# Second attention of a decoder block: where the two halves of a head's output are written

## The chip, the cores and the metric

One core of one Trainium2 chip runs the whole program. The metric is the device time of one execution in microseconds (us), lower is better; given is the median of three runs. Engines are named as in the profile: PE is TensorE, PEld its weight loads, DVE is VectorE, ACT is ScalarE, POOL is GpSimd, SP is SyncE.

## The reference

Four batch elements of 512 rows x 512 features pass through one decoder block: a first attention (32 heads of 16), a selective state-space model on a context (16 states, 512 channels, 512 steps), and a third layer with a causal attention of 16 heads of 128 and a mixture of four experts. The change lies in that causal attention:

```python
q = (h @ wq + bq).reshape(b, s, H, HD).transpose(0, 2, 1, 3)
...
v = (h @ wv + bv).reshape(b, s, H, HD).transpose(0, 2, 1, 3)
...
probs = jax.nn.softmax(scores.astype(jnp.float32), axis=-1).astype(q.dtype)
out = jnp.einsum('bhqk,bhkd->bhqd', probs, v)
out = out.transpose(0, 2, 1, 3).reshape(b, s, H * HD)
return out @ wo + bo
```

## The kernel before

Precision is kept by splitting each float32 operand of a large product into two bf16 halves, high = bf16(x) and low = bf16(x - high); a product then takes three bf16 matmuls (`pe3`, L369 to L371: high x high, high x low, low x high). A head's output is one such operand: `op` holds the two halves for a group of four heads (`G2 = 4`), in one buffer only.

The program is a call of `run` by batch element. In each, every engine has its own instruction stream, and the engines meet only in semaphores. Each stream is strictly in order, so its place in the code is its place in time. The second attention is a loop over `STEPS = 19` steps (s = 0 to 18), software-pipelined over heads: in step s TensorE projects query and key of head s (L705), forms the output of head s - 3 (`values`, L758, PSUM bank 7), transposes the probabilities of head s - 2 (`turn`, L733) and forms the scores of head s - 1 (`scores`, L744). Steps 0, 4, 8 and 12 also project the values of four heads (L711 to L717), steps 7, 11, 15 and 18 also apply the output projection to the last four heads (`project_out`, L772, which waits for `o_lo`, and `project_out_last`, L783). Query, key and output projections share two PSUM banks (ring A), so each of these units needs the bank of the unit two before to be drained.

In the first three batch elements (b = 0, 1, 2) the state-space scan of the next batch element runs beside the attention on the other engines; in the fourth nothing does. Per step with two scan units the streams hold, in this order:

- VectorE (L1759 to L1787): the reciprocal of a softmax sum (L1630), two rope parts of three instructions (L1639, L1644), the first scan and its product (L1614, L1622), the row maxima (L1654), the second scan and product. Steps 7, 8, 11 and 12 have one unit. Steps with an output projection add four sums to `hid` (L1661). Step 17 ends with statistics of the next input, and step 18 has its norm (L1559 to L1570), which the transposes of TensorE (L671) wait for.
- ScalarE (L1216 to L1263): normalising (L1162), decays for the scan (L1132), the copy of a head's output, the copies of the transposed probabilities (L1247), the exponentials (L1257). Behind step 17 comes the root of the next norm (`inv_root`, L1036), ahead of the head copy of step 18.
- GpSimd (L1452 to L1469): for each unit a sum of products (`add_product`, L1407) and an input (L1420), then two rope sums (L1460), then the low half of the head. After step 18 come the last two sums of products (L1468, L1469).

For a head's output ScalarE first copies bank 7 with its bias to the float32 tile `of` (L1232), which frees the bank (`o_free_head`), and then casts `of` to the high half (L1237, `o_hi`); GpSimd subtracts the high half from `of` to give the low half (L1465, `o_lo`). For the first head of a group the high half waits until the last output projection has read `op` (L1236).

Of the kernel before, what the change touches and what calls it, by code (L numbers as in the profile page):

```python
# [24 lines left out]
ACT = mybir.ActivationFunctionType  # L25
# [158 lines left out]
b_full b_free o_full o_free_norm on_done o_free_head ln_stats ln_guess ln_rows ht_hi ht_lo next_hi  # L184
# [22 lines left out]
def build(nc, x, ctx_t, w_qkv, w_out, in_w, xp_w, dt_w, params, bias_rows, be2, chunks, ident, causal,  # L207
          rope, out):
    with ExitStack() as ctx:
# [73 lines left out]
        of, at = carve(at, [S])  # L283
# [134 lines left out]
        def run(b, scan_beside, nxt, front, alone=False):  # L418
# [74 lines left out]
            with nc.Block() as block:  # L493
# [138 lines left out]
                def _(pe):  # L632
# [21 lines left out]
                    def bank_m():  # L654

                        before = M.n - len(m_banks)
                        if M.n == 0:
                            pe.wait_ge(s_["o_free_head"], H2)
                            pe.wait_ge(s_["b_free"], 2 * H2)
                        if before >= 0:  # L660
                            kind, e, i = m_order[before]
                            pe.wait_ge(s_["g_free" if kind == "in" else "y_free"], KC * e + i + 1)
                        return m_bank_at(m_order[M.n])
# [94 lines left out]
                    def values(h):  # L758
                        if h:
                            pe.wait_ge(s_["o_free_head"], h)  # L760
# [271 lines left out]
                def _(act):  # L1032
# [180 lines left out]
                    if attend:  # L1213
                        if scan_beside:
                            load_state(0)
                        for s in range(STEPS):  # L1216
# [10 lines left out]
                            if s >= 3:  # L1227
                                h = s - 3
                                act.wait_ge(s_["o_full"], h + 1)
                                if h:  # L1230
                                    act.wait_ge(s_["o_lo"], h)
                                nc.scalar.activation(of, PS[:, 7], ACT.Identity,  # L1232
                                                     bias=col("bv2", h)).then_inc(s_["o_free_head"], 1)
                                act.wait_ge(s_["o_free_head"], h + 1)
                                if h >= G2 and h % G2 == 0:
                                    act.wait_ge(s_["a_full"], a_pos["wo", h // G2 - 1, T - 1] + 1)  # L1236
                                nc.scalar.activation(op[:, 0, h % G2], of, ACT.Copy).then_inc(s_["o_hi"], 1)  # L1237
# [135 lines left out]
                def _(pool):  # L1373
# [77 lines left out]
                    if attend:  # L1451
                        for s in range(STEPS):  # L1452
# [9 lines left out]
                            if s >= 3:  # L1462
                                h = s - 3
                                pool.wait_ge(s_["o_hi"], h + 1)
                                nc.gpsimd.tensor_tensor(op[:, 1, h % G2], of, op[:, 0, h % G2],  # L1465
                                                        ALU.subtract).then_inc(s_["o_lo"], 1)
# [43 lines left out]
                def _(dve):  # L1510
# [136 lines left out]

                    def row_maxima(h):
# [106 lines left out]
                    if attend:  # L1755
# [3 lines left out]
                        for s in range(STEPS):  # L1759
# [9 lines left out]
                            if units:  # L1769
                                scan(units.pop(0))  # L1770
                            if s in WO_STEP and s < H2:
                                add_out(WO_STEP[s], 3)
# [244 lines left out]
```

## Time and profile before

| | before |
|---|---|
| median of three runs | 2952.52 us (2950.86 to 2958.27) |
| the profiled execution | 2954.48 us, of which the span of the trace is 2952.7 |
| TensorE busy | 2269.2 us (77%) |
| VectorE busy | 1766.4 us (60%) |
| ScalarE busy | 1346.6 us (46%) |
| GpSimd busy | 1257.1 us (43%) |
| granted TensorE clock, mean | 0.884 of 2.4 GHz |

A page of the profile gives busy time by engine, the span in slices, and groups of like instructions by line with the mean duration of one and what ended the idle time before them. The trace behind it can be asked for one line's instructions, for a timeline, and for busy time by stretch.
### The profile page before, as it was taken

What the parts mean: (1) busy time and instruction counts of PE and PEld (TensorE: products, weight loads), DVE (VectorE), ACT (ScalarE), POOL (GpSimd) and SP (SyncE); (2) the same over time, 40 slices, a digit from 0 to 9 for tenths busy, and PEclk for the clock granted to TensorE, in tenths of its full rate; (3) what the DMA queues carried; (4) which work ended last, traced back from release to release, by engine and by line L of the source; (5) the groups of instructions that cost most, each with busy time, mean ns of one, the idle gap of its engine ahead of it and who ended that gap; (6) DMA issues with size and microseconds to landing.
All of it is one profiled execution on the core that took longest, in us unless ns stands there. A gap on an engine that the chain in (4) does not pass through costs nothing. (4 is left out here: it accounts for less than half of the span.)

```text
span 2952.7 us, 28285 instructions
## 1 busy us (share of the span) xinstructions
PE 2269.2 (77%) x9770; PEld 1008.9 (34%) x9936; DVE 1766.4 (60%) x2500; ACT 1346.6 (46%) x2276; POOL 1257.1 (43%) x648
## 2 busy tenths in 40 slices
PE   2455876788767985788867887688858887699979
PEld 0111113344442322344433223344434222344444
DVE  3795747866765736866664645786674662543431
ACT  3423765544533555444542455454543354244432
POOL 0565553976822012876742011696672111221221
PEclk8796877899978997899978998799978898899979
DMA  2229862222232111322214112322215002211211
GB/s 85 57 59 312 288 206 102 73 73 79 72 66 72 19 59 46 116 72 79 72 42 89 40 37 58 103 72 79 79 43 109 30 12 72 75 58 58 67 45 57
DMA packets 72316, 238.46 MB, mean 81 GB/s; under 512 B 10400, under 2 KB 26272, under 8 KB 52464
## 3 DMA queue, kind: packets, MB, share of 16 engines
q1 hardware_dynamic: 46832, 152.76, 17.4%
q10 hardware_dynamic: 25344, 83.90, 8.9%
q8 instruction: 80, 1.31, 0.2%
q14 instruction: 60, 0.49, 0.1%
HBM read 190.35 MB, written 41.68 MB: 79 GB/s over the span
## 5 line engine op out<-in xcount | busy, mean ns | idle before, releaser
L1890 DVE TENSOR_REDUCE nm<-PS 128x1 f32<-128x512 f32 x512 | 333.1, 682 | 209.1 <-PE PS L937 206.5
L1420 POOL TENSOR_TENSOR region<-region 128x1024 f32<-128x1024 f32 x128 | 358.5, 2808 | 120.8 <-DMA region<-xd_d 107.9
L1460 POOL TENSOR_TENSOR region<-region 128x512 f32<-128x512 f32 x128 | 238.9, 1874 | 283.3 <-DVE region L1644 283.3
L1329 ACT ACTIVATE region<-PS 128x1024 f32<-128x1024 f32 x256 | 257.8, 1023 | 191.9 <-PE PS L948 189.6
L369 PE MATMUL PS<-ht,pair 128*128 128x512 bf16 x708 | 280.0, 395 | 46.2 <-ACT region L1170 23.4
L370 PE MATMUL PS<-ht,pair 128*128 128x512 bf16 x763 | 300.8, 394 | 6.8 <-DVE hid L1725 2.8
L371 PE MATMUL PS<-ht,pair 128*128 128x512 bf16 x761 | 298.5, 392 | 0.3
L1614 DVE TENSOR_TENSOR_SCAN region<-region 128x1024 f32<-128x1024 f32 x96 | 279.2, 2908 | 20.9 <-ACT region L1132 19.7
L1407 POOL TENSOR_TENSOR ys<-ys,region 128x1024 f32<-128x1024 f32 x96 | 250.2, 2608 | 13.5 <-DVE region L1622 13.5
L948 PE MATMUL PS<-region 99*128 99x512 bf16 x512 | 197.9, 407 | 61.4 <-ACT region L1329 56.2
L937 PE MATMUL PS<-region 96*128 96x512 bf16 x512 | 213.2, 422 | 39.0 <-DVE nm L1890 23.9
L740 PE MATMUL PS<-identf,region 128*128 128x128 f32 x640 | 113.5, 295 | 151.0 <-ACT region L1247 78.7
L369 PE MATMUL PS<-pair,region 128*128 128x512 bf16 x482 | 188.0, 390 | 21.2 <-ACT region L1170 12.0
L370 PE MATMUL PS<-pair,region 128*128 128x512 bf16 x509 | 197.6, 388 | 5.6 <-DVE region L1525 3.5
L1644 DVE SCALAR_TENSOR_TENSOR region<-PS,par,ropet 64x512 f32<-64x512 f32 x256 | 191.9, 750 | 8.3
L1639 DVE SCALAR_TENSOR_TENSOR region<-PS,par,ropet 128x512 f32<-128x512 f32 x128 | 95.1, 743 | 169.8 <-PE PS L371 169.1
L371 PE MATMUL PS<-pair,region 128*128 128x512 bf16 x499 | 192.8, 386 | 0.2
L1428 POOL TENSOR_TENSOR region<-region 128x512 bf16<-128x512 f32 x32 | 37.8, 1182 | 355.0 <-ACT region L1310 355.0
L752 PE MATMUL PS<-region 128*128 128x128 f32 (+3 forms) x512 | 179.7, 474 | 0.0
L1435 POOL TENSOR_TENSOR region<-region 128x512 bf16<-128x512 f32 x64 | 74.7, 1189 | 238.6 <-ACT region L1187 238.5
L1654 DVE TENSOR_REDUCE nmx<-PS 128x1 f32<-128x128 f32 (+3 forms) x256 | 110.6, 484 | 108.3 <-PE PS L754 108.2
L1247 ACT ACTIVATE region<-PS 128x512 f32<-128x512 f32 (+1 forms) x192 | 100.1, 521 | 157.1 <-PE PS L740 157.1
(221 smaller groups left out, 4351.7 us busy)
## 6 DMA issues: line engine op xcount, KB each, us to landing
pair<-pair_d SPq DMA_DIRECT2D x96, 1024.0 KB, 4.9
region<-xd_d ACTq DMA_DIRECT2D x128, 256.0 KB, 3.8
pair_d<-pair ACTq DMA_DIRECT2D x24, 1024.0 KB, 4.9
region<-stk_d SPq DMA_DIRECT2D x120, 128.0 KB, 5.3
pair<-chunks ACTq DMA_DIRECT2D x12, 1024.0 KB, 7.6
stk_d<-region SPq DMA_DIRECT2D x20, 384.0 KB, 3.2
hid<-chunks ACTq DMA_DIRECT2D x6, 1024.0 KB, 7.9
region<-chunks ACTq DMA_DIRECT2D x6, 1024.0 KB, 8.3
```

The lines of the kernel that those rows point to most:

```text
L369: nc.tensor.matmul(dst, l(0), r(0), start=start, stop=False)
L370: nc.tensor.matmul(dst, l(0), r(1), start=False, stop=False)
L371: return nc.tensor.matmul(dst, l(1), r(0), start=False, stop=stop)
L937: nc.tensor.matmul(dst, qstack(c)[0:KM, h, P * t:P * (t + 1)], kst[0:KM, (HPC * c + h) // R1], start=True, stop=True).then_inc(*A.one())
L948: last = nc.tensor.matmul(dst[:, r], kst[0:KM + 3, g, P * kt:P * (kt + 1)], qstack(c)[0:KM + 3, R1 * g + 2 * r2 + r - HPC * c], start=True ...
L1329: nc.scalar.activation(pt1[:, n % 2, q - 1:q + 1], src, ACT.Exp, scale=SCALE1).then_inc(*Bf.one())
L1407: nc.gpsimd.tensor_tensor(y, y, bx_at(i), ALU.add).then_inc(s_["y_acc"], 1)
L1420: nc.gpsimd.tensor_tensor(bx_at(i), du[:, NE * u:NE * (u + 1)], bb[:, s % 2].unsqueeze(1).to_broadcast([P, NE, S]), ALU.mult).then_inc(s_[ ...
L1460: nc.gpsimd.tensor_tensor(halves(qr[:, s % 2, w]), halves(rp[:, w]), rother[w], ALU.add).then_inc(s_["rope_f"], 1)
L1614: nc.vector.tensor_tensor_scan(flat, da_at(i % 2).rearrange("p e n -> p (e n)"), flat, 0.0, ALU.mult, ALU.add).then_inc(*own.one())
L1644: nc.vector.scalar_tensor_tensor(rother[w][a:a + half], halves(src)[z:z + half], bias[z:z + half], halves(ropet[:, 1])[z:z + half], ALU.ad ...
L1890: nc.vector.tensor_reduce(nm1[:, c % 2, i:i + 1], src, AX.X, ALU.max, negate=True).then_inc(*Af.one())
```

## The change

ScalarE writes the high half straight from PSUM, with the bias added in the same instruction; the float32 tile `of` and L1232's semaphore `o_free_head` are gone. The low half is formed by VectorE from PSUM: (bank 7 + bias) - high half. It stands in VectorE's stream behind the first scan unit of a step, after the third sum of an output projection and ahead of the fourth. TensorE may overwrite bank 7 once `o_lo` has risen. GpSimd's L1465 is gone. The space of `of` is left empty, so that no other tile moves.

```diff
@@ TensorE
                         if M.n == 0:
-                            pe.wait_ge(s_["o_free_head"], H2)
+                            pe.wait_ge(s_["o_lo"], H2)
...
                         if h:
-                            pe.wait_ge(s_["o_free_head"], h)
+                            pe.wait_ge(s_["o_lo"], h)
@@ ScalarE
                                 act.wait_ge(s_["o_full"], h + 1)
-                                if h:
-                                    act.wait_ge(s_["o_lo"], h)
-                                nc.scalar.activation(of, PS[:, 7], ACT.Identity,
-                                                     bias=col("bv2", h)).then_inc(s_["o_free_head"], 1)
-                                act.wait_ge(s_["o_free_head"], h + 1)
                                 if h >= G2 and h % G2 == 0:
                                     act.wait_ge(s_["a_full"], a_pos["wo", h // G2 - 1, T - 1] + 1)
-                                nc.scalar.activation(op[:, 0, h % G2], of, ACT.Copy).then_inc(s_["o_hi"], 1)
+                                nc.scalar.activation(op[:, 0, h % G2], PS[:, 7], ACT.Identity,
+                                                     bias=col("bv2", h)).then_inc(s_["o_hi"], 1)
@@ GpSimd
-                            if s >= 3:
-                                h = s - 3
-                                pool.wait_ge(s_["o_hi"], h + 1)
-                                nc.gpsimd.tensor_tensor(op[:, 1, h % G2], of, op[:, 0, h % G2],
-                                                        ALU.subtract).then_inc(s_["o_lo"], 1)
@@ VectorE
+                    def out_lo(h):
+
+                        dve.wait_ge(s_["o_hi"], h + 1)
+                        nc.vector.scalar_tensor_tensor(op[:, 1, h % G2], PS[:, 7], col("bv2", h), op[:, 0, h % G2],
+                                                       ALU.add, ALU.subtract).then_inc(s_["o_lo"], 1)
...
                             if units:
                                 scan(units.pop(0))
+                            if s >= 3:
+                                out_lo(s - 3)
                             if s in WO_STEP and s < H2:
                                 add_out(WO_STEP[s], 3)
```

## Rows read from the trace of the kernel before

**Rows 1.** The page, costliest groups: line, engine, operation | busy us, mean ns

```profile
L1614 DVE TENSOR_TENSOR_SCAN region<-region 128x1024 f32<-128x1024 f32 x96 | 279.2, 2908 | 20.9 <-ACT region L1132 19.7
```

**Rows 2.** Busy time by stretch: us, each engine's busy time (count), TensorE's clock, DMA

```profile
core 0: us, PE busy (x) PEld busy (x) DVE busy (x) ACT busy (x) POOL busy (x), PEclk, DMA share, GB/s
498.00:860.00 362.00, 291.23 (x1307) 150.91 (x1330) 261.48 (x300) 176.35 (x385) 258.34 (x114) 0.92 0.22 73
586.20:600.11 13.91, 13.08 (x64) 7.18 (x64) 13.65 (x16) 9.59 (x22) 13.61 (x6) 1.00 0.38 113
693.70:716.00 22.30, 19.14 (x90) 9.62 (x90) 12.53 (x19) 8.45 (x20) 11.64 (x7) 1.00 0.27 95
769.88:794.34 24.46, 20.40 (x85) 10.21 (x86) 15.89 (x21) 9.67 (x22) 17.08 (x9) 0.93 0.31 108
2560.00:2842.00 282.00, 254.11 (x1177) 133.26 (x1197) 114.28 (x198) 118.63 (x289) 57.54 (x47) 0.99 0.17 59
```

**Rows 3.** One line's instructions: duration in ns least/median/most, first and last start

```profile
L1232 ACT ACTIVATE region<-PS,par x64: 662/680/690, 548.8 to 2828.4; 128x512 f32<-128x512 f32 x64
...
L1237 ACT ACTIVATE region<-region x64: 629/630/633, 549.5 to 2829.1; 128x512 bf16<-128x512 f32 x64
...
L1644 DVE SCALAR_TENSOR_TENSOR region<-PS,par,ropet x256: 744/750/757, 499.7 to 2793.3; 64x512 f32<-64x512 f32 x128
...
L1614 DVE TENSOR_TENSOR_SCAN region<-region x96: 2280/2754/4493, 506.4 to 2197.2; 128x1024 f32<-128x1024 f32 x96
...
L1407 POOL TENSOR_TENSOR ys<-ys,region x96: 2342/2352/4340, 510.0 to 2210.4; 128x1024 f32<-128x1024 f32 x96
```

**Rows 4.** Timeline of VectorE: start us, us, line; in brackets idle before, releaser

```profile
596.15 2.79 DVE L1614 TENSOR_TENSOR_SCAN region<-region 128x1024 f32<-128x1024 f32 x1
...
615.60 1.53 DVE L1644 SCALAR_TENSOR_TENSOR region<-PS,par,ropet 64x512 f32<-64x512 f32 x2
...
673.98 3.88 DVE L1614 TENSOR_TENSOR_SCAN region<-region 128x1024 f32<-128x1024 f32 x1
...
812.72 4.47 DVE L1614 TENSOR_TENSOR_SCAN region<-region 128x1024 f32<-128x1024 f32 x1 [3.28 <-ACT region L1132]
```

**Rows 5.** Timeline of GpSimd, steps 5 and 6

```profile
591.19 4.48 POOL L1460 TENSOR_TENSOR region<-region 128x512 f32<-128x512 f32 x2
...
595.63 1.16 POOL L1465 TENSOR_TENSOR region<-region 128x512 bf16<-128x512 f32 x1
...
596.75 4.34 POOL L1407 TENSOR_TENSOR ys<-ys,region 128x1024 f32<-128x1024 f32 x1
...
614.62 1.15 POOL L1465 TENSOR_TENSOR region<-region 128x512 bf16<-128x512 f32 x1
```

**Rows 6.** Timeline of TensorE at the start of steps 7, 11 and 15

```profile
615.87 0.59 PE L369 MATMUL PS<-pair,region 128*128 128x512 bf16 x1 [2.71 <-issue]
...
619.97 0.38 PE L369 MATMUL PS<-ht,pair 128*128 128x512 bf16 x1
...
696.12 0.39 PE L369 MATMUL PS<-ht,pair 128*128 128x512 bf16 x1 [1.55 <-DVE region L1644]
...
772.30 0.39 PE L369 MATMUL PS<-ht,pair 128*128 128x512 bf16 x1 [2.90 <-DVE region L1644]
```

**Rows 7.** Timeline of all engines at the seam behind the first attention

```profile
826.57 0.67 ACT L1232 ACTIVATE region<-PS,par 128x512 f32<-128x512 f32 x1
...
827.56 6.81 DVE L1570 TENSOR_SCALAR region<-xt,xbmv,xrs 128x512 f32<-128x512 f32 x4
...
829.09 5.00 POOL L1407 TENSOR_TENSOR ys<-ys,region 128x1024 f32<-128x1024 f32 x2
...
834.51 0.87 PE L671 MATMUL PS<-identf,region 128*128 128x128 f32 x3 [11.49 <-DVE region L1570]
...
857.43 1.91 DVE L1570 TENSOR_SCALAR region<-hid,hbmv,hrs 128x512 f32<-128x512 f32 x4
```

**Rows 8.** Timeline of VectorE in a light step of the fourth attention

```profile
2640.02 0.62 DVE L1654 TENSOR_REDUCE nmx<-PS 128x1 f32<-128x128 f32 x2 [1.10 <-PE PS L754]
```

More of the change, by code:

```diff
@@ L183 @@
 stk_in2 kst_in m_in0 m_in1 ot_in ctx_in dtw_in xd_out b_in0 b_in1 c_in0 c_in1 c_there y_out a_full a_free
-b_full b_free o_full o_free_norm on_done o_free_head ln_stats ln_guess ln_rows ht_hi ht_lo next_hi
+b_full b_free o_full o_free_norm on_done  ln_stats ln_guess ln_rows ht_hi ht_lo next_hi
 bias_in ch_hi ch_lo pair_out0 pair_out1 pair_in0 pair_in1 pair_in2 pair_in3
@@ L282, in build @@
         pt, at = carve(at, [PT_COLS])
-        of, at = carve(at, [S])
+        at += S
         op0 = at
```

## The prediction

> **What bounds the kernel now.** I first looked for the stretches that the change touches. Four of them are a second attention; busy time by stretch [rows 2] gives the first and the fourth (the second and third repeat the first step by step). In the first, VectorE is busy for 261 of 362 us and GpSimd for 258; in the fourth, which has no scan beside it, they have 114 and 58 of 282 us. The reader is to see that the share alone decides nothing: in the step from 586.20 to 600.11 VectorE is busy 13.65 and GpSimd 13.61 of 13.91 us, while the step from 693.70 to 716.00 is a TensorE step, with 19.14 of 22.30 and VectorE idle for almost half. I call the stretch between two reciprocals (L1630) step s, as the loop does. Steps 3, 5, 6, 9, 10, 13, 14, 16 and 17 of each attention with a scan are VectorE's; steps 4, 7, 8, 11, 12 and 15 are TensorE's.
>
> Next I read why VectorE and GpSimd are both full. A scan (L1614) takes 2.28 us at the least and 4.49 at the most, 2.75 in the median, and the sum of products (L1407) 2.35 or up to 4.34 [rows 3]; over 96 scans the mean is 2.91 [rows 1], so 96 x 0.63 = 60 us are waits inside scans. The timelines show for what: the scan at 596.15 takes 2.79 and ends at 598.94, and the L1465 that was running ended at 595.63 + 1.16 = 596.79; the L1407 behind it, from 596.75, takes 4.34, that is 2.3 us from the end of the scan [rows 4, 5]. A scan and a GpSimd operation never overlap; whoever comes second waits for the whole of the first. L1644, which reads PSUM and one SBUF tensor, stays at 744 to 757 ns in 256 instances beside the same GpSimd work [rows 3]: that form does not wait.
>
> The Trainium skill (SBUF — State Buffer, "SBUF: two separate sides") says the same as a rule: VectorE with two SBUF inputs and GpSimd share a port pair by an exclusive lock, held for the whole instruction. Those rows agree.
>
> **The change part by part.** (a) ScalarE. 64 pairs of L1232 (0.68) and L1237 (0.63) [rows 3] become 64 of one form that reads PSUM and writes bf16; I take L1232's 0.68, with 0.63 as the lower bound. ScalarE thus loses 0.63 us a head, 40 us in all. In VectorE's steps it waits for VectorE anyway, in TensorE's steps TensorE's order decides; I count zero, and what it triggers stands under (d).
>
> (b) GpSimd loses 64 L1465 of 1.16 us [rows 5]. Three uses of that time count: (c), (d), (e).
>
> (c) VectorE gets 64 operations that read PSUM, a bias column and one SBUF tensor. The nearest row is L1644, 0.75; bounds 0.68 (L1232's size on ScalarE) and 0.78. They can't meet the lock, by the row of L1644. Queued behind each are the row maxima of the same step, the second scan and the next reciprocal, for which ScalarE's normalising and then TensorE's transposes wait. Their own wait, for the high half, is met early (the scan and product ahead of them end later), but for steps 7, 11, 15 and 18. In 7, 11 and 15 ScalarE writes only when the last output projection has read the buffer; that delays the first maxima by about 1 us, and the second pair waits for TensorE anyway. Zero.
>
> In TensorE's steps and in the whole fourth attention the 0.75 us fits in VectorE's idle time. There the maxima at 2640.02 come after 1.10 us of idle [rows 8]; high half at about 2639.5 plus 0.75 puts them 0.3 us late, and TensorE's next pair of scores comes later still. Zero; without that cover it would be 16 x 0.3 = 5 us.
>
> In VectorE's nine steps there is no cover, and what decides is where the scan then meets GpSimd. Step 5: the maxima end, and the scan arrives, at 596.15 + 0.77 = 596.92. GpSimd ends its rope sums at 591.19 + 4.48 = 595.67 and, with L1465 gone, starts L1407 at 595.63 and holds the lock to 597.98. The scan now waits 1.06 instead of 0.51: the step grows by 1.3. Worked on in the same way, step 6 grows by another 1.3 and step 3 by 1.35. In step 9 it goes the other way: before, the scan at 673.98 took 3.88 [rows 4], 1.6 of it behind the L1407 that L1465 had pushed back; now L1407 starts 0.8 earlier, the scan arrives 0.77 later, and the step shrinks by 0.8; step 10 then grows by 1.25, so +0.5 for the two. Steps 13 and 14 repeat this. Steps 16 and 17: the scan at 812.72 waits 2.2 us now [rows 4]; there the L1465s are gone and the two steps give +0.1 or -2.0, as the scan comes 0.05 us before or after a GpSimd operation; I take -0.9.
>
> (d) The start of steps 7, 11 and 15. TensorE's projection at 615.87 waited 2.71 us [rows 6] for the L1465 of 614.62 + 1.15 [rows 5]. VectorE now delivers it at about 611.3. But the next unit needs the bank that L1644 drains after the reciprocal, which is how steps 11 and 15 start (idle of 1.55 and 2.90 behind L1644) [rows 6]. In step 7 L1644 frees this bank at 615.60 + 1.53 = 617.1 [rows 4], and 2.65 later, at 619.8, after the change; the unit itself began at 619.97 [rows 6], behind the late projection: the gain of the earlier low half is eaten by steps 5 and 6. The idle time only moves and grows, and the clock with it: step 11, idle 1.55, keeps 1.00 and takes 22.30; step 15, idle 2.90, falls to 0.93 and takes 24.46 [rows 2], of which 0.5 is its second scan. A fall costs 1.7. After the change the gap is about 3.5 in step 7 (which pays a fall already, in another place) and 3.4 in step 11. I take the 1.7 in both, and +0.4 in step 15. Steps 5 to 7 then give +1.6 to +2.4, taken as 2.0; 9 to 11 +0.5 + 1.7 = 2.2; 13 to 15 +0.5 + 0.4 = 0.9.
>
> (e) Step 18, the seam to the next batch element. The rows of the norm (L1570) take 6.81 us from 827.56, beside L1465 and, from 829.09, two L1407 that were queued behind it on GpSimd; the same four operations take 1.91 at 857.43, and TensorE waits for them to 834.51 [rows 7]. With L1465 gone, the two L1407 follow their scans and end near 825.5, so the rows take 1.9. Against it stands a new wait: VectorE's low half is ahead of the norm and waits for ScalarE's high half (826.57 + 0.68, behind ScalarE's own root) to 827.3, ends at 828.05, then come 0.8 us of small operations and 1.9 of rows: 830.8 instead of 834.37. -3.5, and TensorE's chain is last there.
>
> Sum for an attention with scan: 1.35 + 2.0 + 2.2 + 0.9 - 0.9 - 3.5 = +2.1 us; times 3 = +6.4; the fourth 0. The profiled execution took 2954.5 (a span of 2952.7), the median is 2952.5, 2 us lower. I put the sum on the median: 2959.
>
> **A rule that speaks against the change.** VectorE is full in nine steps of each such attention and gets more. The Trainium skill (Perfetto Trace Analysis, "Optimizing Scalar/DVE Operations") says that where VectorE is saturated, work may go to ScalarE or even GpSimd, with the reserve that the two share a port. The rows show both sides: 13.65 of 13.91 busy, and 0.5 us of that step is the lock. It is the first rival below.
>
> **The rivals.** 1. VectorE pays in full. It decides if the waits inside scans don't shrink anywhere while the clock falls at steps 7 and 11: 9 x 0.77 = 6.9, plus 2 x 1.7, plus one longer wait of about 0.8, less 3.5 = 7.6 an attention, +23: 2975. For it: steps 3, 5 and 6 above. Against it: step 9, 13 and 17. It begins where two of the four lucky meetings go the other way. Chance 0.22.
>
> 2. The lock relaxes. GpSimd has 1.16 us less in each step and finds itself ahead of VectorE, so that scans come between its operations: of the 20 us of waits in scans per attention some 10 go, against 6.9 paid, and 3.5 from the seam: -6.6 each, -20: 2933. For it: most of the 60 us. Against it: GpSimd's next L1407 simply moves up into the gap. Chance 0.15.
>
> 3. It all cancels because the clock doesn't fall at steps 7 and 11 (a gap of 3.4 us in a busy stretch might not do it): 2.1 - 3.4 = -1.3 an attention, -4: 2949. Chance 0.15.
>
> 4. The change holds bank 7 until the low half is out, and the next head's values wait for it. That would show as TensorE waiting for VectorE ahead of L767. The low half is out some 5 us ahead of it in every step that I followed; I give it no chance of its own.
>
> **How the numbers follow.** The forecast case, 2959 with its own range from 2951 to 2966, has 0.48. The range of 8 in 10 takes in rival 3 and most of the way to the other two: 2942 to 2973. A measurement of this kernel can tell about 0.3%, 8.9 us, from no change. Slower by more: rival 1 and 0.15 of the forecast case, 0.37. Faster by more: rival 2 and a little of rival 3, 0.18. Within: 0.45.
>
> **What would show it.** Right: a scan in step 5 that waits about 1 us, a shorter wait in step 9, L1570 at the seam down from 6.8 to about 1.9 us with TensorE's start 3.5 us sooner, step 11 at about 24 instead of 22.30 with a clock below 1.00, the fourth attention unchanged, L1644's new neighbour at 0.75 everywhere. Wrong: a new operation that is stretched beside GpSimd (then it does meet the lock), a fourth attention that is longer than before, or the L1407 pair still beside the norm. The forecast is most easily wrong in the meetings of scan and GpSimd, since each is decided by a few tenths of a us and is repeated three times alike.

## The result, and the profile after

| | before | after |
|---|---|---|
| median of six runs | 2956.2 us (2950.86 to 2967.35) | 2972.84 us (2967.05 to 2981.07) |
| ratio, with its 95% interval | | 1.0054 (1.003 to 1.0078) |
| span of the profiled execution | 2952.7 us | 2972.4 us |

The changed kernel is slower by some 16 us. The forecast was 2959, +6.4 over its own base: the sign came out as forecast, the size did not.

The page of the kernel after, its span, engines and costliest groups (line, engine, operation | busy us, mean ns | idle before it, what ended that):

```profile
span 2972.4 us, 28161 instructions
PE 2274.7 (77%) x9770; PEld 1009.0 (34%) x9936; DVE 1798.9 (61%) x2564; ACT 1307.7 (44%) x2212; POOL 1177.8 (40%) x584
...
L1605 DVE TENSOR_TENSOR_SCAN region<-region 128x1024 f32<-128x1024 f32 x96 | 279.8, 2915 | 20.9 <-ACT region L1132 19.7
L1403 POOL TENSOR_TENSOR ys<-ys,region 128x1024 f32<-128x1024 f32 x96 | 237.2, 2471 | 77.8 <-DVE region L1613 77.8
```

GpSimd has 79 us less than before, ScalarE 39 less, VectorE 32 more, and yet the kernel is longer. The group of the scans is the same as in [rows 1], 279.8 against 279.2 us: taking 64 instructions from GpSimd gave back nothing of the time that the scans wait for it. GpSimd's remaining work simply starts earlier and meets the scans elsewhere.

The lines concerned, with their durations in ns (least/median/most) and first and last start:

```profile
L1605 DVE TENSOR_TENSOR_SCAN region<-region x96: 2278/2593/4478, 509.9 to 2213.4; 128x1024 f32<-128x1024 f32 x96
...
L1403 POOL TENSOR_TENSOR ys<-ys,region x96: 2337/2348/4326, 513.5 to 2218.8; 128x1024 f32<-128x1024 f32 x96
...
L1232 ACT ACTIVATE region<-PS,par x64: 662/680/688, 552.3 to 2848.1; 128x512 bf16<-128x512 f32 x64
...
L1642 DVE SCALAR_TENSOR_TENSOR region<-PS,par,region x64: 743/746/752, 557.7 to 2848.8; 128x512 bf16<-128x512 f32 x64
```

ScalarE's one operation costs what the first of its two did [rows 3], and VectorE's new one is 0.75 us in every one of its 64 places.

**Step by step.** A step is the time from one reciprocal (L1630 before, L1621 after) to the next, read from VectorE's timeline. For the first attention with a scan, in us:

```
step            2     3     4     5     6     7     8     9    10
before      15.86 15.86 26.56 13.91 14.65 25.08 24.00 15.18 14.68
after       15.85 17.11 25.49 15.11 15.88 24.80 24.00 14.38 15.88

step           11    12    13    14    15    16   sum, 2 to 16
before      22.30 24.01 15.18 14.69 24.46 14.94   281.36
after       24.52 24.01 14.37 15.88 24.96 14.16   286.40
```

That is +5.0; the second and third attention give +4.5 (286.13 - 281.66) and +4.4 (286.09 - 281.65). The fourth, which has no scan, takes 241.87 us over these steps, against 241.89.

The other part is the seam. It begins with the reciprocal of step 17. In us behind it: the norm's statistics start at 12.54 before and 14.91 after; the norm's rows end at 25.09 (18.28 + 6.81) and 23.72 (21.81 + 1.91); the next norm, L1549 before and L1540 after, comes at 42.17 and 42.86. The three seams cost +0.69, +0.68 and +1.02. Together 13.9 + 2.4 = 16.3 us, beside 16.6 between the medians. The two profiled spans differ by more, 19.7 us, because the first reciprocal comes 3.5 us later in the trace of the kernel after, behind code that is the same in both. (It falls anywhere from 522.8 to 533.5 us in the traces of this study, so I compare steps and not instants.)

Busy time by stretch of the kernel after: steps 5, 11 and 15, which answer to [rows 2], and the stretch from the norm's rows to the next norm. Columns: us, each engine's busy time (count), TensorE's granted clock, DMA share, GB/s.

```profile
589.91:605.02 15.11, 14.28 (x67) 7.87 (x67) 14.85 (x17) 9.17 (x21) 14.66 (x6) 1.00 0.36 104
699.96:724.48 24.52, 20.49 (x85) 9.97 (x88) 13.10 (x19) 7.81 (x19) 9.97 (x5) 0.86 0.26 86
778.74:803.70 24.96, 20.80 (x85) 10.30 (x86) 16.54 (x21) 9.04 (x21) 12.82 (x7) 0.87 0.32 106
841.58:860.72 19.14, 17.88 (x73) 9.35 (x76) 8.38 (x17) 3.67 (x5) 0.00 (x0) 0.77 0.06 10
```

The same stretch of the kernel before:

```profile
834.37:851.45 17.08, 15.68 (x73) 8.75 (x76) 8.29 (x17) 3.65 (x5) 0.00 (x0) 0.91 0.06 12
```

Step 5 is still full on VectorE and GpSimd at once, and 1.2 us longer. Step 11 has lost its 1.00. The stretch behind the norm takes 2.06 us more with the same 73 matmuls, at a clock of 0.77 instead of 0.91.

VectorE's timeline of step 5 after, the operations that answer to [rows 4]:

```profile
598.27 0.74 DVE L1642 SCALAR_TENSOR_TENSOR region<-PS,par,region 128x512 bf16<-128x512 f32 x1
598.93 1.67 DVE L1651 TENSOR_REDUCE nmx<-PS 128x1 f32<-128x128 f32 x4
600.52 3.33 DVE L1605 TENSOR_TENSOR_SCAN region<-region 128x1024 f32<-128x1024 f32 x1
```

The scan takes 3.33, 1.05 over its least; 1.06 was forecast. TensorE's timeline, three starts that speak to the forecast:

```profile
623.33 0.61 PE L369 MATMUL PS<-ht,pair 128*128 128x512 bf16 x1 [5.02 <-DVE region L1635]
...
827.75 4.63 PE L767 MATMUL PS<-region 128*128 128x512 f32 x8 [1.07 <-DVE region L1642]
...
841.73 3.69 PE L671 MATMUL PS<-identf,region 128*128 128x128 f32 x16 [9.35 <-DVE region L1561]
```

The first is the gap at the start of step 7: 5.02 us, all in one piece now, and the first matmul behind it takes 0.61, that is 1.2 GHz, where 0.38 is 2.4 GHz. I had put it at 3.5 (and that of step 11 at 3.4). The second is the wait of the fourth rival, the values of the last head waiting for the low half; I had given it no chance. It is there in six places, two in each attention with a scan (0.46 and 1.08 us), 4.6 us in all; the statistics of the norm, which the seam waits for, come later than these values end (832.77 against 832.38). The third is the seam.

The seam in VectorE's timeline, from step 17's first scan on, after:

```profile
821.31 4.47 DVE L1605 TENSOR_TENSOR_SCAN region<-region 128x1024 f32<-128x1024 f32 x1 [3.28 <-ACT region L1132]
825.81 1.22 DVE L1613 TENSOR_TENSOR region<-region,PS 128x1024 f32<-128x1024 f32 x1
826.95 0.74 DVE L1642 SCALAR_TENSOR_TENSOR region<-PS,par,region 128x512 bf16<-128x512 f32 x1
827.61 3.99 DVE L1605 TENSOR_TENSOR_SCAN region<-region 128x1024 f32<-128x1024 f32 x1
...
832.77 2.46 DVE L1519 BATCH_NORM_STATS2 xbst<-xt 128x6 f32<-128x512 f32 x4
...
838.22 0.75 DVE L1642 SCALAR_TENSOR_TENSOR region<-PS,par,region 128x512 bf16<-128x512 f32 x1 [2.36 <-ACT region L1232]
...
839.67 1.91 DVE L1561 TENSOR_SCALAR region<-xt,xbmv,xrs 128x512 f32<-128x512 f32 x4
```

And in GpSimd's:

```profile
821.29 2.34 POOL L1416 TENSOR_TENSOR region<-region 128x1024 f32<-128x1024 f32 x1
827.11 2.34 POOL L1403 TENSOR_TENSOR ys<-ys,region 128x1024 f32<-128x1024 f32 x1 [3.48 <-DVE region L1613]
```

The first scan of step 17 arrives 0.02 us behind GpSimd's L1416 and waits 2.2 us for it, as it did before [rows 4]: this was the tie that I could not call, and it was lost. The second loses too, and that I had not looked at: L1403 is no longer held back by the low half in front of it, starts at 827.11 on the first scan's product, and the scan of 827.61 finds it running and takes 3.99. So the statistics start 2.37 us later behind the reciprocal. From there the seam goes as forecast: the rows of the norm take 1.91 instead of 6.81, although the low half ahead of them waits 2.36 us for ScalarE.

### The profile page after: what moved, and what is told of

Same layout as the page of the kernel before. It is cut to its first block and busy times, and to the rows that moved or that the text cites. A ratio compares the mean times of both kernels' runs of the same rounds, so it can differ in the third digit from the quotient of the medians.

```text
span 2972.4 us, 28161 instructions
## 1 busy us (share of the span) xinstructions
PE 2274.7 (77%) x9770; PEld 1009.0 (34%) x9936; DVE 1798.9 (61%) x2564; ACT 1307.7 (44%) x2212; POOL 1177.8 (40%) x584
## 5 line engine op out<-in xcount | busy, mean ns | idle before, releaser
L1416 POOL TENSOR_TENSOR region<-region 128x1024 f32<-128x1024 f32 x128 | 378.1, 2960 | 127.7 <-DMA region<-xd_d 114.8
L1456 POOL TENSOR_TENSOR region<-region 128x512 f32<-128x512 f32 x128 | 232.9, 1826 | 400.9 <-DVE region L1635 400.9
L1605 DVE TENSOR_TENSOR_SCAN region<-region 128x1024 f32<-128x1024 f32 x96 | 279.8, 2915 | 20.9 <-ACT region L1132 19.7
L1403 POOL TENSOR_TENSOR ys<-ys,region 128x1024 f32<-128x1024 f32 x96 | 237.2, 2471 | 77.8 <-DVE region L1613 77.8
L1630 DVE SCALAR_TENSOR_TENSOR region<-PS,par,ropet 128x512 f32<-128x512 f32 x128 | 95.1, 743 | 177.8 <-PE PS L371 177.1
L1162 ACT ACTIVATE region<-region,rc 128x128 f32<-128x128 f32 (+3 forms) x256 | 122.8, 550 | 95.2 <-DVE rc L1621 95.2
```

Of the source, the lines that this page charges most:

```text
L1403: nc.gpsimd.tensor_tensor(y, y, bx_at(i), ALU.add).then_inc(s_["y_acc"], 1)
L1416: nc.gpsimd.tensor_tensor(bx_at(i), du[:, NE * u:NE * (u + 1)], bb[:, s % 2].unsqueeze(1).to_broadcast([P, NE, S]), ALU.mult).then_inc(s_[ ...
L1456: nc.gpsimd.tensor_tensor(halves(qr[:, s % 2, w]), halves(rp[:, w]), rother[w], ALU.add).then_inc(s_["rope_f"], 1)
L1605: nc.vector.tensor_tensor_scan(flat, da_at(i % 2).rearrange("p e n -> p (e n)"), flat, 0.0, ALU.mult, ALU.add).then_inc(*own.one())
```

## The experiments

Three questions were open. Is it VectorE's 0.75 us that costs, or the order in which the shortened GpSimd queue meets the scans? Is the clock of the TensorE steps part of the cost? And what is the seam worth by itself?

**No low half at all.** TensorE waits for the high half only, at the output projection and wherever it waited for the low half before it wrote bank 7. VectorE sets the low halves to zero once, ahead of each attention.

```diff
 def out_lo(h):
-    dve.wait_ge(s_["o_hi"], h + 1)
-    nc.vector.scalar_tensor_tensor(op[:, 1, h % G2], PS[:, 7], col("bv2", h), op[:, 0, h % G2],
-                                   ALU.add, ALU.subtract).then_inc(s_["o_lo"], 1)
...
-                        pe.wait_ge(s_["o_lo"], G2 * (g + 1))
+                        pe.wait_ge(s_["o_hi"], G2 * (g + 1))
```

> The changed kernel without the low half: VectorE's 64 operations are left out (the low half of a head's output is zero), GpSimd's are absent as in the changed kernel, TensorE waits for the high half. It shows GpSimd's relief alone. Theory A (what a step costs is set by where a scan meets a GpSimd operation): the sum of products on GpSimd now starts right behind the rope sums and is ahead of the second scan with or without VectorE's operation, so steps 5, 6, 9 and 10 keep the changed kernel's 15.1, 15.9, 14.4 and 15.9 us although 0.77 us of VectorE's work is gone from each; the time falls only at the seam, by 1.4 us an attention, to about 2966. Theory B (VectorE pays for each operation): each of these steps is 0.77 us shorter than in the changed kernel (14.3, 15.1, 13.6, 15.1), 7 us an attention, about 2950.

Measured: 2954.19 us, 1.0006 times the kernel before (0.9993 to 1.0019). Step 5 in VectorE's timeline, then in GpSimd's, then as a stretch:

```profile
593.10 3.98 DVE L1605 TENSOR_TENSOR_SCAN region<-region 128x1024 f32<-128x1024 f32 x1
```

```profile
592.59 2.35 POOL L1403 TENSOR_TENSOR ys<-ys,region 128x1024 f32<-128x1024 f32 x1
```

```profile
583.16:598.26 15.10, 14.27 (x67) 7.86 (x67) 14.84 (x16) 8.96 (x21) 14.65 (x6) 1.00 0.31 104
```

This is the plainest result of the study. VectorE has the same operations in this step as before the change, and the step still takes 15.10 instead of 13.91: the scan arrives at 593.10, half a microsecond behind an L1403 that begins 592.59, and takes 3.98. Steps 5, 6, 9 and 10 are 15.10, 15.89, 14.37 and 15.89, within 0.01 of the changed kernel. In these steps the loss comes from what left GpSimd, not from what VectorE got. In step 3 it is the other way: 15.88, as before the change, so there VectorE's operation costs its 1.25. The waits inside the 96 scans grow: their mean is 3011 ns, against 2908 before and 2915 in the changed kernel.

The time was nearer to the rival's figure all the same, because of three other places: step 17 takes 2.4 us less than in the changed kernel (12.54 to the statistics), nothing stands ahead of the norm, and in the first two attentions steps 7 and 11 take about 1.1 and 0.5 less. These two steps are not a price of VectorE's operation, though. Step 11 in the first attention and in the third:

```profile
692.11:716.08 23.97, 19.93 (x85) 9.79 (x88) 12.55 (x19) 7.82 (x19) 9.99 (x5) 0.93 0.25 88
2069.46:2094.24 24.78, 20.74 (x85) 10.02 (x88) 12.55 (x18) 7.82 (x19) 9.98 (x5) 0.86 0.24 85
```

The idle time at their start is 5.04 and 5.03 us, as in the changed kernel (5.02), and yet one step is at 0.93 and the other at 0.86, with 24.78 us against the changed kernel's 24.5. Step 7 does the same: 23.70 in the first attention and 25.17 in the third.

**GpSimd keeps an operation of the same size** in the place of the one removed. It writes to a spare tensor; everything else is as in the changed kernel.

```diff
+                            if s >= 3:
+                                h = s - 3
+                                pool.wait_ge(s_["o_hi"], h + 1)
+                                if h:
+                                    pool.wait_ge(s_["o_free_head"], h)
+                                nc.gpsimd.tensor_tensor(spare_lo[:], ropet[:, 0], wqkv[:, 0, 0, 0:S],
+                                                        ALU.subtract).then_inc(s_["o_free_head"], 1)
```

> The changed kernel, with GpSimd still doing a subtraction of the old shape in the old place (into a spare tile that nothing reads). It shows VectorE's operation without the relief. Theory A: in step 5 the scan arrives at 596.92 on the old scale, 0.17 us after GpSimd has gone on from the subtraction to the sum of products (596.75), and waits 2.2 us: step 5 takes about 16.4; at the seam the norm rows take 6.8 us again. Some 8 us an attention more than the changed kernel, about 2995. Theory B (relief has no part in it): steps as in the changed kernel (15.1, 15.9), only the seam loses 4 us, about 2984.

Measured: 2997.5 us, 1.014 (1.0105 to 1.0174). Step 5 in VectorE's timeline and in GpSimd's:

```profile
599.16 4.44 DVE L1613 TENSOR_TENSOR_SCAN region<-region 128x1024 f32<-128x1024 f32 x1
```

```profile
598.00 1.15 POOL L1464 TENSOR_TENSOR spare_lo<-ropet,wqkv 128x512 bf16<-128x512 f32 x1
599.11 2.35 POOL L1404 TENSOR_TENSOR ys<-ys,region 128x1024 f32<-128x1024 f32 x1
```

Step 5 takes 16.24 (16.4 expected) and step 6 16.98. The scan comes 0.05 us behind the sum of products that the spare operation pushed back, and waits for the whole of it. VectorE's operation added alone therefore costs 2.3 us in step 5, three times its size, and GpSimd's, taken away as well, gives 1.1 of that back. The two effects don't add: each decides only in what order scan and product meet. Step 17 shows it best. Up to the statistics it takes 12.54 us with the relief alone (the kernel without a low half), 13.21 here, with VectorE's operation alone, and 14.91 with both.

One expectation missed in its place and not in its size: the rows of the norm took 1.91 us and not 6.8, and began 24.70 us behind the reciprocal. What waited for GpSimd's two products, from 842.96 on, were small operations ahead of the rows:

```profile
843.05 2.27 DVE L1560 TENSOR_TENSOR xrn<-xvv,xrn 128x4 f32<-128x4 f32 x1
845.35 2.27 DVE L1562 TENSOR_SCALAR xrn<-xrn 128x4 f32<-128x4 f32 x1
```

Each takes 0.16 or 0.17 us in the kernels before and after. With 0.4 us in the one ahead of them the wait is 4.6 us, nearly the 4.9 by which the rows had been longer before.

**ScalarE in two steps, as before**, the rest as changed.

```diff
-                                nc.scalar.activation(op[:, 0, h % G2], PS[:, 7], ACT.Identity,
-                                                     bias=col("bv2", h)).then_inc(s_["o_hi"], 1)
+                                nc.scalar.activation(of, PS[:, 7], ACT.Identity,
+                                                     bias=col("bv2", h)).then_inc(s_["o_free_head"], 1)
+                                act.wait_ge(s_["o_free_head"], h + 1)
+                                nc.scalar.activation(op[:, 0, h % G2], of, ACT.Copy).then_inc(s_["o_hi"], 1)
```

> The changed kernel with ScalarE's part undone: the float32 copy of bank 7 and the cast are two passes again, VectorE's low half still comes from PSUM. Theory A: ScalarE's 0.63 us is off every path but the seam, where VectorE waits for the high half: +0.6 us an attention, steps 3 to 16 within 0.1 us of the changed kernel, about 2975. Rival: ScalarE's pass is on the chain of the transposes in each step, then every step of TensorE is longer by up to 0.63 us and the fourth attention's 11.95 with them, about +25.

Measured: 2970.05 us, 1.0058 (1.0039 to 1.0077), so no different from the changed kernel. VectorE's steps are the changed kernel's (17.10, 15.11, 15.89 and so on), and the fourth attention takes 241.90. At the seam, where the low half waits for ScalarE, the norm's rows start 0.67 us later (22.48 behind the reciprocal). The expectation missed in TensorE's steps: they differ both ways, step 11 of the first attention with 23.92 instead of 24.52, step 4 of the second with 26.13 instead of 25.35, and the clock with them, between 0.93 and 0.86. In the traces the 40 us that ScalarE lost are worth 1.7 us over the steps of the three attentions and 1.7 over the seams, which the medians can't tell from nothing.

**The low half from two SBUF tensors.** ScalarE in two steps, and VectorE subtracts from the f32 copy instead of PSUM. Bank 7 is free again once ScalarE has copied it, as before the change.

```diff
-                        nc.vector.scalar_tensor_tensor(op[:, 1, h % G2], PS[:, 7], col("bv2", h), op[:, 0, h % G2],
-                                                       ALU.add, ALU.subtract).then_inc(s_["o_lo"], 1)
+                        nc.vector.tensor_tensor(op[:, 1, h % G2], of, op[:, 0, h % G2],
+                                                ALU.subtract).then_inc(s_["o_lo"], 1)
```

> VectorE forms the low half, but from the float32 tile in SBUF (two SBUF inputs) that ScalarE writes, as before the change, in two passes. Theory A (an operation with two SBUF inputs waits for a running GpSimd operation): 0.69 us in the fourth attention, up to 3 us beside GpSimd, 1.8 us in step 5, and those steps grow by 1 us or more against the changed kernel; about 2985. Rival (the form makes no difference): 0.69 everywhere and the changed kernel's time, 2973.

Measured: 2977.74 us, 1.0087 (1.0063 to 1.0112). The line's instructions (ns), and one of them in step 5:

```profile
L1646 DVE TENSOR_TENSOR region<-region x64: 682/729/2737, 549.0 to 2851.1; 128x512 bf16<-128x512 f32 x64
```

```profile
589.81 1.67 DVE L1646 TENSOR_TENSOR region<-region 128x512 bf16<-128x512 f32 x1
```

The same arithmetic with both tensors in SBUF does meet GpSimd: up to 2737 ns, where the form with PSUM never passed 752. But the wait is mostly only moved: the scan behind it finds GpSimd further on (2.83 instead of 3.33 in step 5), and a step grows by 0.45 (15.56, 16.31), not by the 1 us that was expected.

**A repeated unit behind the gap.** The first output projection unit of each group runs twice, to give TensorE more work there; the second pass writes the same values.

```diff
-                        for h in range(G2):
+                        for again in range(2 if t == 0 and scan_beside else 1):
+                            for h in range(G2):
```

> The changed kernel; in steps 7, 11 and 15 of the first three attentions TensorE forms the first output projection twice into the same bank (12 matmuls more, 2.6 us at 2.4 GHz), in the gap in which it waits for VectorE (5.0 us in step 11 of the changed kernel). Theory A (step 11 got 2.2 us longer than before because the gap grew and the clock fell behind it): the clock of step 11 is back at 1.00, steps 11 and 15 become 1.7 to 2.5 us shorter (step 11 about 22.3 to 22.8), step 7 as well; 15 us in all, about 2958. Rival (the 2.2 us are not the clock but a later bank): step 11 keeps 24.5 and the time 2973.

Measured: 2963.28 us, 1.0039 (1.0022 to 1.0055). The median is 9.6 us under the changed kernel's, with more matmuls (a unit has 12). The kernel before, run beside each, was 3 us lower this time, and the two ratios' intervals overlap; the traces are clearer, with 8.8 us less over the steps of the three attentions. Steps 7, 11 and 15 as stretches, and TensorE's timeline at the start of step 7, then of step 11:

```profile
617.45:639.74 22.29, 18.52 (x87) 9.43 (x88) 13.11 (x19) 7.82 (x19) 9.99 (x5) 1.00 0.28 95
694.01:718.00 23.99, 20.22 (x87) 9.81 (x88) 13.12 (x20) 7.82 (x19) 9.99 (x5) 0.93 0.26 87
772.28:796.75 24.47, 20.38 (x86) 10.26 (x86) 16.54 (x21) 9.05 (x21) 12.82 (x7) 0.93 0.32 108
```

```profile
619.87 0.39 PE L369 MATMUL PS<-ht,pair 128*128 128x512 bf16 x1 [2.42 <-DVE region L1636]
...
696.44 0.39 PE L369 MATMUL PS<-ht,pair 128*128 128x512 bf16 x1 [2.44 <-DVE region L1636]
...
697.35 0.63 PE L370 MATMUL PS<-ht,pair 128*128 128x512 bf16 x1
...
700.73 0.38 PE L369 MATMUL PS<-pair,region 128*128 128x512 bf16 x1
```

The repeated unit cuts the gap to half. In step 7 every matmul behind it is at 2.4 GHz and the step takes 22.29 instead of 24.80. In step 11 the same gap, longer by 0.02 us, is followed by 3.4 us at 1.2 GHz (697.35 to 700.73), and only 0.5 us comes back, where 1.7 to 2.2 had been expected. So the clock is part of the changed kernel's time, 2.5 us in step 7 (which paid it before as well) and up to 2.2 in step 11 (24.52 against 22.30 at 1.00). The gap's length does not decide it: in the second attention step 7 has 2.44 us too and keeps 1.00, and all three attentions have their step 11 at 0.93.

**The last low half of an attention behind the norm's rows.**

```diff
-                            if s >= 3:
+                            if s >= 3 and not (joined and s == STEPS - 1):
                                 out_lo(s - 3)
...
                                 norm_rows(lnx, xt, xn)
+                                out_lo(s - 3)
```

> The changed kernel; in step 18 the low half of the last head stands behind the four norm rows in VectorE's stream, not ahead of the norm. Theory A (the new wait for the high half costs the seam 1.4 us): the norm rows start 1.4 us sooner, 20.4 us after the reciprocal of step 17 and not 21.8, 4 us in all, about 2969. Rival (the path behind the seam is held by the clock or by the last projection, which waits for this low half): the norm starts sooner and the statistics 42.9 us behind the reciprocal do not move.

Measured: 2963.1 us, 1.0035 (1.0021 to 1.005). The rows of the norm come first, and the stretch behind them:

```profile
833.52 1.91 DVE L1561 TENSOR_SCALAR region<-xt,xbmv,xrs 128x512 f32<-128x512 f32 x4
835.35 0.74 DVE L1642 SCALAR_TENSOR_TENSOR region<-PS,par,region 128x512 bf16<-128x512 f32 x1
```

```profile
835.43:852.52 17.09, 15.93 (x75) 8.73 (x76) 8.96 (x19) 3.64 (x5) 0.00 (x0) 0.91 0.05 11
```

The norm's rows start 1.16 us earlier behind the reciprocal (20.65 against 21.81), as the wait of 2.36 asked for. The next norm comes 3.2 us earlier: the other 2.06 are the clock, 0.91 in this stretch instead of 0.77. Three seams at 3.2 make 9.6 us, two thirds of it the clock, about which more below. The median is 9.7 under the changed kernel's, but the kernel before was 3 us lower this time as well, and the intervals of the two ratios overlap: the 9.6 us rest on the traces.

**The kernel before, with its last two products moved ahead of the last low half.** Nothing goes to VectorE.

```diff
+                            if scan_beside and s == STEPS - 1:
+                                add_product(NUNIT - 2)
+                                add_product(NUNIT - 1)
                             if s >= 3:
                                 h = s - 3
                                 pool.wait_ge(s_["o_hi"], h + 1)
...
-                        if scan_beside:
-                            add_product(NUNIT - 2)
-                            add_product(NUNIT - 1)
```

> The kernel before, with one thing moved on GpSimd: in step 18 its last two sums of products stand ahead of the low half of the last head and not behind it. Theory A (the norm rows took 6.81 us because these two hold the lock): they end before the norm, only the low half meets it, and the rows take 3.1 us at the most: -3.7 us a seam, up to -11 in all, about 2941; less by up to 2 us a seam if TensorE starts at the lower clock behind it. Rival (the rows wait for something else): 6.8 us and no change.

Measured: 2940.66 us, 0.9957 (0.9944 to 0.9971), faster than both. The norm's rows in VectorE's timeline, and GpSimd's beside it:

```profile
832.43 2.76 DVE L1570 TENSOR_SCALAR region<-xt,xbmv,xrs 128x512 f32<-128x512 f32 x4
```

```profile
823.19 6.57 POOL L1407 TENSOR_TENSOR ys<-ys,region 128x1024 f32<-128x1024 f32 x2 [0.39 <-DVE region L1622]
832.85 1.15 POOL L1468 TENSOR_TENSOR region<-region 128x512 bf16<-128x512 f32 x1 [3.09 <-ACT region L1237]
```

The products are done before the norm; its rows meet only the low half, 2.76 us instead of 6.81, and the next norm comes at 38.35 us behind the reciprocal instead of 42.17. Three seams at 3.8 give 11.5 us, and the median is 12.5 us under that of the kernel before. (The profiled span is 12.4 shorter, partly by chance: its first reciprocal comes 5.6 us later, and steps 2 to 16 take 3.7 us less, 3.4 of them in step 4.) What the change wins at the seam is to be had by order alone.

**The same, with the repeated unit in the third group only**, where step 15 starts:

```diff
-                        for h in range(G2):
+                        for again in range(2 if t == 0 and scan_beside and g == 2 else 1):
+                            for h in range(G2):
```

> The kernel before_seam, and in step 15 of the first three attentions the first output projection is formed twice into its bank, in the 2.9 us gap after which the clock was 0.93. Theory A: the clock of step 15 is 1.00 and the step takes 22.8 us instead of 24.46, -5 us against before_seam, about 2936. Rival (a gap of a few tenths of a us in place of 2.9 is not enough, or other causes hold it): 24.5 as before.

Measured: 2937.74 us, 0.9951 (0.9931 to 0.997). Step 15 without and with it:

```profile
774.53:798.99 24.46, 20.45 (x86) 10.20 (x86) 15.89 (x20) 9.67 (x22) 17.07 (x9) 0.93 0.32 108
```

```profile
768.90:791.67 22.77, 20.91 (x96) 10.59 (x94) 15.89 (x20) 9.67 (x22) 17.08 (x9) 1.00 0.35 116
...
827.88:846.97 19.09, 18.27 (x75) 9.39 (x76) 8.39 (x17) 3.67 (x5) 0.00 (x0) 0.77 0.06 10
```

Step 15 gives 1.69 us at a clock of 1.00, as expected; the gap at its start is 0.31 us instead of 2.90. But the stretch behind the norm, the last line, is at 0.77 and takes 19.09: it gives back 2 us, in the other two attentions as well. Over the three attentions and their seams, up to the next norm, the trace is no shorter than without the repeated unit (957.8 against 956.0 us), and the ratio of each kernel lies within the interval of the other.

## Why the prediction was right and wrong

The terms of the sum for the first attention, in us. For step 17 and the seam, "measured" is the part up to the start of the statistics, then from there to the end of the norm's rows, then to the next norm.

| term | forecast | measured |
|---|---|---|
| steps 3 and 4 | +1.35 | +1.25 - 1.07 = +0.2 |
| steps 5 to 7 | +2.0 | +1.20 + 1.23 - 0.28 = +2.15 |
| steps 9 to 11 | +2.2 | -0.80 + 1.20 + 2.22 = +2.6 |
| steps 13 to 15 | +0.9 | -0.81 + 1.19 + 0.50 = +0.9 |
| steps 16 and 17 | -0.9 | -0.78 + 2.37 = +1.6 |
| the norm, up to its rows' end | -3.5 | 8.81 - 12.55 = -3.7 |
| behind the norm, the clock | no term | 19.14 - 17.08 = +2.1 |
| sum | +2.1 | +5.7 |

**What held.** The new operation at 0.75 everywhere; ScalarE's saving worth nothing that can be measured; the fourth attention unchanged; and the walk through the meetings of scan and GpSimd, which gave steps 3, 5, 6, 9, 10, 13 and 14 within 0.1 us each. The reason given was right too: without any operation added on VectorE, steps 5, 6, 9 and 10 are the same. The third rival fell, since step 11 did lose its clock. The second, that the lock relaxes, has the mean scan against it, 2915 ns after 2908, and 3011 with the relief alone. The first has its price nearly in full, but not its reason: VectorE's nine steps took 6.05 us more, against its 6.9, yet 2.45 of that is there with nothing added on VectorE. Step 3 is its own, and step 17 takes both halves of the change.

**What failed, first: step 17 in part (c).** I worked out two outcomes, +0.1 and -2.0, for a tie of 0.05 us, and took a value between them. The tie was lost by 0.02 us, and then the step went beyond both: its second scan met the L1403 that the missing L1465 let start earlier. This is the very thing that I had worked out for step 5, and did not carry on into step 17. With +2.37 in the place of some -0.1 it is 2.5 of the 3.6 us by which the sum was short.

**Second: part (e) ended at the norm.** The start of TensorE's chain came 3.7 us sooner behind the statistics, -3.5 forecast, and I stopped there. The stretch behind it ran at 0.77 instead of 0.91, +2.1. Whether this follows from the change itself is not settled: the kernels of this study fall at one of two levels (below), one of them at both, and the one that only moves the low half behind the norm has the faster one.

**Two errors that cancelled.** The gaps at the start of steps 7 and 11 were 5.02 us and not 3.5 and 3.4: of the idle time at such a start I had moved only a part. The clock fell for longer (0.86 in step 11, not 0.93), and that step paid 2.22 instead of 1.7. That the longer gap is the reason is not shown: the kernel without a low half has the same gap, and took 23.97 at 0.93 in one attention and 24.78 at 0.86 in another. Against that, step 4 was 1.07 us shorter where zero was taken. I don't ascribe that to the change: the kernel with only its last two products moved is unchanged up to there, and its step 4 takes 25.56, against 26.56 in the profile of before. The kernel with the repeated unit in step 15 has both: 25.55, 25.55 and 26.65 in its three attentions, at 0.93, 0.93 and 0.87.

**The fourth rival** was given no chance, because the low half was out some 5 us ahead in the steps that I had followed. It is there in steps 16 and 17, which I had not followed to their end: 0.46 us at 812.83 and 1.07 us at 827.75. It is small, but it is the same omission.

On the range: the measured time lies at its upper end, beyond the forecast case's own 2951 to 2966. It was the bounds of the first rival that held it, not its mechanism.

**The rule against the change.** These two engines wait for each other's whole operations, and moving work from one to the other gained nothing in the steps: the group of scans is the same to 0.6 us, and taking the operation from GpSimd without giving it to VectorE cost 1.2 us in step 5. The Trainium skill (Perfetto Trace Analysis, "Optimizing Scalar/DVE Operations") warns of this in the words "offloading operations between those two might not help"; the runs agree, and put the loss at 0.5%.

## To carry to other kernels

Where VectorE's scans and GpSimd exclude each other, a queue that gets shorter need not be a gain: walk each step through to the next one and see where the operations then meet, and give a tie of a few hundredths both its outcomes in the range instead of a mean. Walk the last step of a loop with the same care as the first, as its queue ends differently, and carry the walk on until the next point at which two kernels can be compared, with TensorE's clock in each stretch. And look first for what order alone can give: two lines moved ahead of one wait gained 0.43% here, where the change of engines lost 0.54%.

## What the runs showed of the hardware

**The form of the operands decides whether VectorE waits.** The same subtraction takes 743 to 752 ns in all 64 places when one input is in PSUM, and 682 to 2737 ns when both are in SBUF. The Trainium skill (SBUF — State Buffer, "SBUF: two separate sides") names two SBUF inputs as a form that takes the pair shared with GpSimd; the 64 places agree. The norm's rows, with one SBUF tensor as input, wait as well: 1.91 us alone and 6.81 beside GpSimd [rows 7]. The page has certain two-port modes of VectorE lock too; no run here shows which mode an instruction had.

**The clock behind the norm has two levels, and the gap before it doesn't tell them apart.** From the end of the norm's rows to the next norm in the first attention, with 73 to 75 matmuls recorded:

```
kernel                         TensorE idle before   stretch   clock
before                               11.49 us        17.08     0.91
low half from SBUF                   11.12           17.07     0.91
low half behind the norm              8.19           17.09     0.91
before, products moved                7.67           17.09     0.90
after                                 9.35           19.14     0.77
no low half                           8.03           19.00     0.78
before, products moved, unit twice    8.07           19.09     0.77
```

The three kernels not listed are at the lower level there, with 18.89 to 19.49. An idle time of 8.19 us goes with one level, and 8.03 us with the other. The kernel that keeps GpSimd's operation has both: 19.48 at 0.76 in its first two attentions and 17.43 at 0.88 in its third, behind 12.2 and 12.5 us of idle time. TensorE's timeline tells what the difference is. After, the projections behind the transposes run at 1.2 GHz (0.63 each) for another 4 us:

```profile
846.90 0.63 PE L371 MATMUL PS<-pair,region 128*128 128x512 bf16 x1
...
850.31 0.38 PE L370 MATMUL PS<-pair,region 128*128 128x512 bf16 x1
```

With the low half behind the norm they start at 2.4 GHz:

```profile
839.95 0.38 PE L369 MATMUL PS<-pair,region 128*128 128x512 bf16 x1 [1.01 <-DVE region L1516]
```

What decides when the clock comes back is open; no run varied it by itself. It is 2.1 us a seam, as much as most terms of the forecast.

**What a fall of the clock costs.** A gap of 1.55 us left 1.00 in the step [rows 2, 6]; 2.42 left 1.00 and 2.44 gave 0.93; 2.90 gave 0.93 and 5.02 gave 0.86. It is no rule by length: 5.04 gave 0.93 in the kernel without a low half, and 2.44 left 1.00 in step 7 of the second attention with the repeated unit. The price is half of the time at 1.2 GHz. In step 7 after it lasts from 623.33 to 628.43, 5.1 us, and the step is 2.5 longer than the one at 1.00; in the step of the repeated unit where it was 3.4 us, 1.7 (23.99 against 22.29). Repeating a unit of 12 matmuls earned between 0.5 and 2.5 us in every step where it was tried, but in the one kernel where only step 15 had it, the clock behind the norm took it back.
